# Four graph layers on one core: the front half rebuilt as two long pipelines with the edge work laid into them

## Chip, cores and metric

The kernel runs on one core of a Trainium2 chip. The metric is the device time of one execution in microseconds (us). One profiled execution gives the rows quoted below; its own time stands beside its span in the table of the section on the profile.

## What is computed

A graph with 50,000 nodes of 128 features (f32) and 12,500 edges, sorted by destination, goes through four layers; after each, the layer's result is added to its input and normalised over the features:

```
x = _layernorm(x + _L0_gnn_ref(x, ...))   # GCN: relu(gcn_conv(x, W1)), gcn_conv(., W2)
x = _layernorm(x + _L1_gnn_ref(x, ...))   # GINE: relu(x[src] + edge_attr) summed by dst, then an MLP
x = _layernorm(x + _L2_gnn_ref(x, ...))   # GAT with a softmax over edges, batch norm, relu
x = _layernorm(x + _L3_gnn_ref(x, ...))   # max-difference aggregation, two layer norms, FFN 128-512-128
```

In a `gcn_conv`, `out = segment_sum(norm * h[src], dst) + b` with self-loops, `deg` the number of edges that reach a node plus one, and `norm = rsqrt(deg[src]) * rsqrt(deg[dst])`.

## The kernel before

Nodes are padded to 98 groups of 512 (`GROUPS`), edges to 25 chunks of 512 (`CHUNKS`), which are 100 columns of 128 (`ECOLS`). Only nodes that some edge reaches differ from a dense computation. So each layer first treats every node as if it had no edges ("dense"), and then one row per destination (its last edge, `is_rep`) is computed again with the messages and kept behind the nodes in the same table, at row `NPAD` + slot. `node_map` in DRAM holds for each node the row that counts and its degree.

The phases run one after the other, each in a block with a barrier behind it:

- `setup_phase` loads matrices and indices. It broadcasts all 12,800 destinations to 128 partitions (`dst_bc`, 6.4 MB), compares neighbours into `same` (L378) and counts the run lengths with one scan of 12,800 columns (L380). `repeat_rows_phase` copies constant rows.
- `map_phase` lets GpSimd scatter 100 columns of (row, degree) into `node_map` (L491), 100 indirect DMAs, while VectorE and TensorE fold some matrices. Then the degrees are read back as the mask `alone` (L508, L515).
- `dense_front_phase` takes the 98 groups through the GCN and the GINE. Per group TensorE runs two 128x512 products (`Ma`, `Mb`, L649 and L650), eight products of 128 columns into `C`, a transpose of x1 (`T`), `F` (L1_W2), `E` (L1_W1), `H` (L2_W), a transpose of x2 and the sums `Gram`. VectorE adds biases and residuals (L751, L756, L763, L773), takes the statistics of both norms (L202), computes both norms' factors in one chain of 21 small instructions (`Norms.chain`) that are laid between the others, and applies the first (L280). GpSimd looks up 200 columns in `node_map` (L633) and gathers 200 columns of x (L637), which SyncE stores as `x_ends`.
- `edge_gcn1_phase`, `edge_gcn2_phase` and `edge_gine_phase` each take the 25 chunks through the edge part of the two layers; `edge_gcn2_phase` needs all of the first one's rows, since it gathers them, and `edge_gine_phase` all of the second one's.
- `edge_gat_phase`, `batch_norm_phase` and `back_phase` follow.

Each engine works through its own queue in order, and the order is written by hand: in a phase, every engine runs the same steps, and a stage with lag L treats group step - L (`MM1, MM2, NORM1, ... = 1, 2, 3, ...`). Waits on semaphores bind the engines. The looped phases are hardware loops of four steps (`run_steps`). All loads and stores of SyncE wait in its one queue; the indirect DMAs wait in GpSimd's.

Of the kernel before, what the change touches and what calls it, by code (L numbers as in the profile page):

```python
# [11 lines left out]
P = 128  # L12
# [162 lines left out]
NORM_LINKS = 8 + RSQRT_LINKS + 1  # L175


class Norms:

    def __init__(self, scope, count, last, masked=None):

        cols = count * TILES
        self.last = last
        self.masked = masked
        self.links = NORM_LINKS + (1 if masked else 0)
        self.stats = scope.ring("stats", 2, (P, cols, 6))
        self.work = scope.sb("norm_work", [P, 4, cols])  # L190
        self.result = scope.ring("norm_result", 2, (P, 3, cols))
        self.sem = scope.sem("norm_link")
        self.init = scope.sem("norm_init")

    def prepare(self, ve):
        for k in range(2):
            ve.memset(self.stats[k][:, :, :], 1.0).then_inc(self.init, 1)
        ve.wait_ge(self.init, 2)

    def take(self, ve, step, which, buf, chain):  # L200
        for j in range(TILES):
            last = ve.bn_stats(self.stats[step.offset % 2][:, which * TILES + j, :], tile(buf, j))  # L202
            if j < TILES - 1:
                next(chain, None)
        return last

    def chain(self, ve, step, measured):
        if isinstance(step.i, int) and step.i > self.last:
            return
        for sem, item in measured:  # L210
            if item:
                need(ve, sem, item)
                break
        base = step.i * self.links
# [1892 lines left out]
```

## Time and profile before

| | us |
|---|---|
| median of 3 runs | 3395.3 (3394.39 to 3409.43) |
| the profiled execution | 3395.33 |
| its span, first to last instruction | 3393.6 |
| setup and repeated rows | 0 to 92 |
| map and mask | 92 to 263 |
| dense front | 263 to 1155 |
| edge GCN 1, edge GCN 2, edge GINE | 1155 to 1306, to 1491, to 1722 |
| edge GAT and batch norm | 1722 to 1967 |
| back phase | 1967 to 3393.6 |

The stages are read from the first and last instructions of each phase in the timeline. In a table of windows, each engine's busy time is the union of its instructions in the window. In the timeline, the first number is the start of an instruction, the second how long it took; engines overlap an instruction with the next, so the distance from start to start tells what one costs when the engine is full.

### The profile page before, as it was taken

To read this page: it belongs to the slowest core of one execution; us is meant where nothing else is said; L and a number is where in the kernel's file an instruction comes from. 1 tells how busy PE (TensorE), PEld (TensorE's weight loads), DVE (VectorE), ACT (ScalarE), POOL (GpSimd) and SP (SyncE) were. 2 spreads that over 40 slices of the span, in tenths; PEclk is the share of its full clock that TensorE was granted. 3 is DMA by queue.
4 is the path that set the end of the run, shared out by engine and by line. 5 is a ranking of instruction groups with operands and counts; after the bars stand their busy time and mean duration, and the time that the engine had idled before them with its cause. 6 is when DMAs were issued, how large, how long until landed. Compare 5 with 4: busy or idle time off the path is not lost. (4 is left out here: it accounts for less than half of the span.)

```text
span 3393.6 us, 63667 instructions
## 1 busy us (share of the span) xinstructions
PE 2523.6 (74%) x15922; PEld 1968.0 (58%) x15922; DVE 2666.3 (79%) x10688; ACT 1718.5 (51%) x3730; POOL 1887.7 (56%) x2910
## 2 busy tenths in 40 slices
PE   0006999999999594326610959999999999999992
PEld 0004777777777473224510847776676777777771
DVE  5107888888888776979955779998998999999971
ACT  0003666666666473214410726666666666666661
POOL 0666555555655124637555066666665755455887
PEclk9999999999999796558955869999999999999996
DMA  3005666666666474645551222323222322223310
GB/s 118 1 1 143 215 216 213 212 216 211 216 213 207 137 210 118 165 123 150 145 150 42 77 98 79 108 95 96 92 97 86 104 93 78 85 91 96 92 47 22
DMA packets 376795, 420.51 MB, mean 124 GB/s; under 512 B 64753, under 2 KB 281744, under 8 KB 376171
## 3 DMA queue, kind: packets, MB, share of 16 engines
q1 hardware_dynamic: 342956, 366.33, 34.1%
q0 software_dynamic: 33600, 51.40, 6.2%
q8 instruction: 100, 1.64, 0.2%
q14 instruction: 139, 1.14, 0.1%
HBM read 224.45 MB, written 194.54 MB: 123 GB/s over the span
## 5 line engine op out<-in xcount | busy, mean ns | idle before, releaser
L1878 ACT ACTIVATE bk_g<-bk_G,sh_f_b_less 128x512 f32<-128x512 f32 x492 | 338.6, 688 | 383.9 <-PE bk_G L1818 375.8
L146 PE MATMUL bk_O<-sh_mats,bk_g 128*128 128x128 f32 x3936 | 523.3, 276 | 0.0
L146 PEld LDWEIGHTS bk_O<-sh_mats,bk_g 128*128 128x128 f32 x3936 | 482.7, 193 | 0.0
L1818 PE MATMUL bk_G<-bk_tT,sh_mats 128*128 128x512 f32 x984 | 470.3, 606 | 0.0
L1621 POOL TENSOR_TENSOR bk_rstd<-bk_chain_v,bk_power 128x16 f32<-128x16 f32 x132 | 403.7, 3058 | 10.3
L1818 PEld LDWEIGHTS bk_G<-bk_tT,sh_mats 128*128 128x128 f32 x984 | 163.8, 190 | 232.4 <-ACT bk_g L1878 161.0
L735 ACT ACTIVATE fr_x2h<-fr_pre,fr_norm_result 128x128 f32<-128x128 f32 x392 | 161.5, 482 | 227.9 <-DVE fr_norm_result L264 227.9
L649 PE MATMUL fr_Ma<-fr_xfm,sh_mats 128*128 128x512 f32 x196 | 110.5, 646 | 218.7 <-DMA fr_xfm<-in_x_fm 216.5
L1609 POOL TENSOR_TENSOR bk_chain_d<-bk_stats 128x16 f32<-128x16 f32 x132 | 32.5, 246 | 360.3 <-DVE bk_stats L1632 359.5
L1847 ACT ACTIVATE bk_x<-bk_x4p,bk_shift,bk_rstd 128x128 f32<-128x128 f32 x492 | 202.0, 491 | 36.1 <-POOL bk_shift L1623 36.1
L202 DVE BATCH_NORM_STATS2 fr_stats<-fr_pre 128x6 f32<-128x128 f32 x784 | 219.3, 288 | 0.0
L146 PE MATMUL bk_O<-sh_centre,bk_tT 128*128 128x128 f32 x984 | 193.4, 278 | 28.5 <-DVE bk_u L1896 27.8
L1911 DVE SCALAR_TENSOR_TENSOR bk_t1p<-bk_Y,bk_rstd,sh_fold_bias 128x128 f32<-128x128 f32 x492 | 137.8, 343 | 63.4 <-PE bk_Y L146 28.8
L146 PEld LDWEIGHTS bk_O<-sh_centre,bk_tT 128*128 128x128 f32 x984 | 150.5, 193 | 34.2 <-issue 31.7
L649 PEld LDWEIGHTS fr_Ma<-fr_xfm,sh_mats 128*128 128x128 f32 x196 | 29.7, 191 | 236.2 <-DMA fr_xfm<-in_x_fm 186.1
L146 PEld LDWEIGHTS fr_C<-sh_mats,fr_r1a 128*128 128x128 f32 x784 | 128.7, 195 | 48.6 <-issue 48.6
L1896 DVE SCALAR_TENSOR_TENSOR bk_u<-bk_O,bk_rstd,sh_ln_g 128x128 f32<-128x128 f32 x492 | 136.9, 342 | 25.0 <-POOL bk_shift L1623 23.1
L1855 ACT ACTIVATE bk_n<-bk_t1p,bk_rstd 128x128 f32<-128x128 f32 x492 | 156.4, 396 | 0.0
L146 PE MATMUL fr_C<-sh_mats,fr_r1a 128*128 128x128 f32 x784 | 153.2, 278 | 0.0
L146 PE MATMUL fr_C<-sh_mats,fr_r1b 128*128 128x128 f32 x784 | 153.0, 277 | 0.0
L633 POOL DMA_INDIRECT fr_got_src<-node_map,fr_idx_src x100 | 109.6, 1096 | 76.7 <-POOL fr_idx_dst L629 76.7
L1739 POOL DMA_INDIRECT bk_src_rows<-x2h,bk_src_idx x100 | 120.2, 1202 | 39.1 <-POOL bk_src_idx L1751 19.7
(377 smaller groups left out, 7573.2 us busy)
## 6 DMA issues: line engine op xcount, KB each, us to landing
bk_xh<-x2h SPq DMA_DIRECT2D x123, 512.0 KB, 3.9
x2h<-fr_x2h SPq DMA_DIRECT2D x98, 512.0 KB
fr_xfm<-in_x_fm SPq DMA_DIRECT2D x98, 256.0 KB, 3.7
fr_xin<-in_x SPq DMA_DIRECT2D x98, 256.0 KB, 4.5
h<-fr_h SPq DMA_DIRECT2D x98, 256.0 KB, 4.3
x<-fr_x SPq DMA_DIRECT2D x98, 256.0 KB, 2.1
out<-bk_x SPq DMA_DIRECT2D x98, 256.0 KB, 2.2
x_ends<-fr_x_ends SPq DMA_DIRECT2D x100, 128.0 KB, 4.7
```

What stands on the lines that cost most here:

```text
L146: last = pe.matmul(tile(out, j), tile(operand, j), matrix, start=(n == 0), stop=(n == len(pairs) - 1))
L202: last = ve.bn_stats(self.stats[step.offset % 2][:, which * TILES + j, :], tile(buf, j))
L649: pe.matmul(bMa[:, :], mat["L0_W1a"], xfm[it.slot][:, :], start=True, stop=True)
L735: last = act.activation(x2h[it.slot][:, j, X2:X2 + P], tile(pre2[it.slot], j), ACT.Identity, bias=shift, scale=rstd)
L1621: pool.tensor_tensor(rstd[:, 0:cols], v, self.power[:, 0:cols], ALU.pow).then_inc(self.sem, 1)
L1739: pool.indirect_dma_start(src_rows[it.slot][:, j, :], None, dram.x2h, bass.IndirectOffsetOnAxis(ap=src_idx[it.slot][:, j:j + 1], axis=0))\
L1818: pe.matmul(bG[k % BANKS][:, :], mat["F1" + "abcd"[k]], tT[it.slot][:, :], start=True, stop=True).then_inc(q["mmg"], 1)
L1847: last = act.activation(tile(x4[it.slot], j), tile(x4p[it.slot], j), ACT.Identity, bias=shift[:, j:j + 1], scale=rstd[:, LN3 + j:LN3 + j + 1])
L1855: last = act.activation(tile(n1[it.slot], j), tile(t1p[it.slot], j), ACT.Copy, scale=rstd[:, LN1 + j:LN1 + j + 1])
L1878: act.activation(g[k][it.slot][:, :], bG[k % BANKS][:, :], ACT.Gelu, bias=sh.f1_b_less[:, k:k + 1]).then_inc(q["gelu"], 1)
L1896: scaled = ve.scalar_tensor_tensor(out=tile(u, j), in0=tile(bO[it.slot], j), scalar=rstd[:, LN2 + j:LN2 + j + 1], in1=tile(sh.ln2_g_4, j), ...
L1911: scaled = ve.scalar_tensor_tensor(out=tile(t1p[it.slot], j), in0=tile(bY, j), scalar=rstd[:, LN0 + j:LN0 + j + 1], in1=tile(sh.fold_bias_ ...
```

## The change

`edge_gat_phase`, `batch_norm_phase` and `back_phase` stay as they are. What stands ahead of them becomes three blocks:

- `setup_phase` loads the destinations as 100 rows of 128 and counts with scans of 128 columns in each row, a scan over the 100 row ends, and a second scan of the rows that starts from what was carried over; a reversed pair of scans takes each run's degree to all its edges, so that `dst_root` is known here. `same` is written to DRAM as one row in bf16 and broadcast back (3.2 MB).
- `gcn_phase` first folds the matrices, and then takes 98 groups and 25 chunks, one behind the other, through the GCN's products (123 items, 129 steps). GpSimd scatters the map, looks up the 100 source columns only, and gathers the rows of x at both ends of each edge into the rings `xs` and `xd`. Since the GCN's sum commutes with its first product, the message of an edge is `xs * src_root * dst_root`, plus `xd / deg` at the last edge of a run; it is formed from the gathered rows in SBUF, transposed and scanned between the dense steps from `FIRST_EDGE` = 62 on, one chunk in 2.4 steps, and the result (`u_all`, 25 chunks in SBUF) feeds the edge items 98 to 122. `x_ends` is gone; one gathered side is stored as `x_own`.
- `gine_phase` takes the same 123 items through the GINE and `H` (137 steps). Beside steps 4 to 59 it does the second edge half of the GCN, one chunk in two steps, and beside steps 60 to 112 the gathers and scans of the GINE. Both norms' statistics are worked out for two groups at once (`PairNorms`), with the chunk's as a third set of columns.

All loops of the new phases are written out step by step instead of looping in hardware. The new norm is applied on ScalarE in both phases. The diff, cut to what matters here:

```diff
+                sp.wait_ge(fw_ready, 1)
+                sp.dma_start(dram.same_row.rearrange("a (t p) -> (a t) p", p=P), fw_half[:, :]).then_inc(fw_stored, 16)
+                sp.wait_ge(fw_stored, 16)
+                sp.dma_start(sh.same[:, :], dram.same_row.to_broadcast([P, EPAD])).then_inc(same_loaded, 16)
...
-                link(ve.tensor_tensor(sh.same[:, 1:EPAD], dst_bc[:, 1:EPAD], dst_bc[:, 0:EPAD - 1], ALU.is_equal))
-
-                link(ve.tensor_tensor_scan(count_bc[:, :], sh.same[:, :], ones_row[:, 0:1].to_broadcast([P, EPAD]),
-                                           0.0, ALU.mult, ALU.add))
...
+                link(ve.tensor_tensor_scan(part[:, :], fw[:, :], ones[:, :], 0.0, ALU.mult, ALU.add))
...
+                link(ve.tensor_tensor_scan(chain_rows[:, 0, 1:N + 1], flag_rows[:, 0, :], bSmall[0:1, 0:N], 0.0,
+                                           ALU.mult, ALU.add))
+                ve.nop().then_inc(chained, 1)
+                ve.wait_ge(carried, 1)
+                link(ve.tensor_copy(carry[:, 0:1], bSmall[0:N, 0:1]))
+                link(ve.tensor_tensor_scan(count[:, :], fw[:, :], ones[:, :], carry[:, 0:1], ALU.mult, ALU.add))
...
+        MM1, MM2, PRE, CHAIN, NORM, KEEP = 3, 4, 5, 7, 9, 10
+        STEPS = ALL + MM2 + 2
+        FIRST_EDGE = 62
...
+        def edge_step(k):
+            return FIRST_EDGE + 12 * k // 5
+
+        def edges_at(st, lag):
+            return [k for k in range(CHUNKS) if edge_step(k) + lag == st]
...
+                for t_ in range(N):
+                    pool.indirect_dma_start(dram.map, bass.IndirectOffsetOnAxis(ap=sh.rep_rows[:, t_:t_ + 1], axis=0),
+                                            sh.map_rows[:, t_, :], None, bounds_check=NPAD - 1,
+                                            oob_is_err=False).then_inc(q["scattered"], 16)
+                pool.wait_ge(q["scattered"], 16 * N)
+                for t_ in range(N):
+                    pool.indirect_dma_start(sh.src_map[:, t_, :], None, dram.map,
+                                            bass.IndirectOffsetOnAxis(ap=sh.src_cols[:, t_:t_ + 1], axis=0))\
+                        .then_inc(q["looked"], 16)
+                for k in range(CHUNKS):
+                    after(pool, q["msg_done"], k - 3)
+                    left(pool, own_stored, k)
                     for j in range(TILES):
+                        t_ = k * TILES + j
+                        for rows, cols in ((xs, sh.src_cols), (xd, sh.dst_cols)):
+                            pool.indirect_dma_start(rows[k % 4][:, j, :], None, dram.x,
+                                                    bass.IndirectOffsetOnAxis(ap=cols[:, t_:t_ + 1], axis=0))\
+                                .then_inc(landed[k % 4], 16)
...
+                        after(pe, q["relu1"], n - 1)
+                        pe.matmul(bMa[n % 2][:, :], mat["L0_W1a"], rows, start=True, stop=True)
+                        pe.matmul(bMb[n % 2][:, :], mat["L0_W1b"], rows, start=True, stop=True).then_inc(q["mm1"], 1)
+                    for k in edges_at(st, 2):
+                        pe.wait_ge(q["msg_done"], k + 1)
+                        after(pe, q["summed"], k - 1)
+                        transpose4(pe, bS[k % 2], msg[k % 2], sh.ident[:, :]).then_inc(q["src_T"], 1)
+                    n = st - MM2
+                    if 0 <= n < ALL:
+                        pe.wait_ge(q["relu1"], n + 1)
+                        after(pe, q["h2_out"], n - 1)
+                        product_nm(pe, bC[n % 2], [(r1a[n % 2], mat["L0_W2a"]), (r1b[n % 2], mat["L0_W2b"])])\
...
+                    if st == FIRST_EDGE - 1:
+                        edge_weights()
+                    n = st - PRE
+                    if 0 <= n < GROUPS:
+                        arrived(ve, xin_loaded, n)
+                        after(ve, q["x1_done"], n - 5)
+                        ve.tensor_tensor(pre1[n % 6][:, :], xin[n % 6][:, :], sh.b2_4[:, :], ALU.add)\
...
+                    for k in edges_at(st, 1):
+                        ve.wait_ge(q["scaled_done"], k + 1)
+                        arrived(ve, landed, k, 2 * TILES)
+                        after(ve, q["src_T"], k - 1)
+                        for j in range(TILES):
+                            c = k * TILES + j
+                            last = ve.scalar_tensor_tensor(out=tile(msg[k % 2], j), in0=xd[k % 4][:, j, :],
+                                                           scalar=sh.own_weight[:, c:c + 1], in1=tile(scaled[k % 2], j),
+                                                           op0=ALU.mult, op1=ALU.add)
+                            next(chain, None)
+                        last.then_inc(q["msg_done"], 1)
...
+        T1, MM3, MM4, PRE, CHAIN, NORM, T2, MMH, KEEP = 3, 4, 5, 6, 8, 10, 11, 12, 13
+        T_SRC, SCAN, T_SUM, PRE_E, NORM_E, KEEP_E = 4, 5, 6, 7, 10, 11
+        FIRST_GINE = 62
...
+        def gcn_at(st, lag):
+
+            c, odd = divmod(st - lag, 2)
+            return [c] if not odd and 0 <= c < CHUNKS else []
+
+        def gine_at(st, lag):
+
+            k, odd = divmod(st - FIRST_GINE - lag, 2)
+            return [k] if not odd and 0 <= k < CHUNKS else []
```

What this makes of the queues, at three places. First GpSimd, ahead of and in the dense groups (`map_*` and `fr_*` are tiles of the map and dense phases; `got` the looked-up entries):

```order
L487 COPY map_idx<-sh_rep_rows 128x4
L488 COPY map_rows<-shf_map_rows 128x8
L491 DMA node_map<-map_rows,map_idx 50176x2 x4
L435 UNCONDITIONAL_BRANCH
L105 ISA
L518 UNCONDITIONAL_BRANCH
L523 AFFINE_SELECT shf_alone<-shf_alone 128x4
L503 UNCONDITIONAL_BRANCH
L105 ISA
L611 UNCONDITIONAL_BRANCH
L614 MEMSET fr_x2h 128x4x4 x4
```

Now, in `gcn_phase` (`ga_*`), the whole of the map stands in one queue ahead of the first gather of x:

```order
L546 UNCONDITIONAL_BRANCH
L549 DMA node_map<-shf_map_rows,sh_rep_rows 50176x2 x100
L554 DMA shf_src_map<-node_map,sh_src_cols 128x2 x100
L563 DMA ga_xs<-in_x,sh_src_cols 128x128
L563 DMA ga_xd<-in_x,sh_dst_cols 128x128
```

The copies of indices are gone, the destination look-ups too, and no block ends between scatter, look-up and gather.

Second VectorE, where `edge_gcn2_phase` treated a chunk alone (`e_*`), around the scan:

```order
L202 BN_STATS e_stats<-e_pre 128x6
L840 SCALAR_TENSOR_TENSOR e_sums<-sh_same,e_sums,e_S 128x512
L254 SCALAR_TENSOR_TENSOR e_norm_result<-e_norm_work,e_norm_result 128x4
L248 TENSOR_TENSOR e_norm_work<-e_norm_result 128x4
L251 TENSOR_TENSOR e_norm_work<-e_norm_work 128x4
L254 SCALAR_TENSOR_TENSOR e_norm_result<-e_norm_work,e_norm_result 128x4
```

Now the same scan in an odd step of `gine_phase` (`gb_*`; `gb_pre` belongs to the dense group, `gb_pre_e` and `gb_w` to the chunk):

```order
L1013 TENSOR_TENSOR gb_pre<-gb_x,shf_l1b_4 128x512
L436 TENSOR_TENSOR gb_norm_work<-gb_norm_result 128x12
L1030 SCALAR_TENSOR_TENSOR gb_sums<-sh_same,gb_sums,gb_S 128x512
L439 TENSOR_TENSOR gb_norm_work<-gb_norm_work 128x12
L1036 TENSOR_TENSOR gb_pre_e<-gb_aux,shf_b_4 128x512
L442 SCALAR_TENSOR_TENSOR gb_norm_result<-gb_norm_work,gb_norm_result 128x12
L1041 TENSOR_TENSOR gb_w<-gb_A,gb_own 128x512
L436 TENSOR_TENSOR gb_norm_work<-gb_norm_result 128x12
L1047 SCALAR_TENSOR_TENSOR gb_pre_e<-gb_w,sh_dst_root,gb_pre_e 128x128
```

The chunk's scan and sums stand between the dense group's own two additions (L1013 and L1055), and each small instruction of the chain has a large one behind it.

Third TensorE in the dense groups, before (`fr_*`), one step from the transpose of x1 on:

```order
L138 MATMUL fr_T<-sh_ident,fr_x 128x128 x4
L146 MATMUL fr_F<-sh_mats,fr_r 128x128 x4
L670 MATMUL fr_E<-fr_x1T,sh_mats 128x512
L146 MATMUL fr_H<-sh_mats,fr_x2T 128x128 x4
L682 MATMUL fr_T<-sh_ident,fr_x2h 128x128 x4
L688 MATMUL fr_Gram<-fr_x2h 128x130 x4
L649 MATMUL fr_Ma<-fr_xfm,sh_mats 128x512
L650 MATMUL fr_Mb<-fr_xfm,sh_mats 128x512
```

Now, an even step of `gine_phase` beside a chunk (`gb_A` and `gb_S` are the chunk's transposes):

```order
L138 MATMUL gb_T<-sh_ident,gb_x 128x128 x4
L899 MATMUL gb_T<-sh_ident,gb_x2h 128x128 x4
L138 MATMUL gb_A<-sh_ident,gb_sums 128x128 x4
L138 MATMUL gb_S<-sh_ident,gb_rows 128x128 x4
L146 MATMUL gb_F<-sh_mats,gb_r 128x128 x4
L932 MATMUL gb_E<-gb_x1T,sh_mats 128x512
L146 MATMUL gb_H<-sh_mats,gb_x2T 128x128 x4
L944 MATMUL gb_Gram<-gb_x2h 128x130 x4
```

`Ma`, `Mb` and `C` have moved to the phase ahead, and both transposes stand in front of the products, followed by the chunk's two.

## Rows read from the trace of the kernel before

**Rows 1.** Windows: length, busy us of PE, PEld, DVE, ACT, POOL, clock, DMA share, GB/s.

```profile
0.00:92.00 92.00, 3.09 (x10) 2.36 (x10) 50.01 (x44) 0.00 (x0) 1.26 (x8) 1.00 0.35 108
92.00:263.00 171.00, 3.75 (x16) 3.48 (x16) 6.72 (x25) 1.92 (x2) 106.21 (x151) 1.00 0.06 3
263.00:1155.00 892.00, 812.39 (x5294) 649.55 (x5294) 757.64 (x3806) 545.57 (x1078) 490.10 (x804) 0.98 0.64 203
1155.00:1306.00 151.00, 129.99 (x800) 97.57 (x800) 100.56 (x225) 99.80 (x275) 31.93 (x25) 0.92 0.61 174
1306.00:1491.00 185.00, 49.45 (x200) 39.06 (x200) 157.77 (x812) 41.16 (x100) 100.82 (x125) 0.50 0.53 142
1491.00:1722.00 231.00, 144.06 (x750) 106.71 (x750) 199.34 (x802) 93.83 (x200) 134.60 (x150) 0.82 0.49 143
```

**Rows 2.** Timeline of the setup, and DMA issues with size and time to landing.

```profile
40.17 26.82 DVE L380 TENSOR_TENSOR_SCAN set_count_bc<-sh_same,set_ones_row 128x12800 f32<-128x12800 bf16 x1
...
set_dst_bc<-in_dst_row SPq DMA_DIRECT2D x1, 6400.0 KB, 18.3
```

**Rows 3.** GpSimd's indirect DMAs: ns min/median/max, first and last start; the mask's load.

```profile
L491 POOL DMA_INDIRECT node_map<-map_rows,map_idx x100: 973/976/1153, 93.5 to 241.5; - x100
...
252.76 0.37 SPq L508 DMA_DIRECT2D mask_deg<-node_map  x1
...
L633 POOL DMA_INDIRECT fr_got_dst<-node_map,fr_idx_dst x100: 952/958/1614, 266.2 to 1099.3; - x100
...
L1306 POOL DMA_INDIRECT g_gat_own<-x2h,e_h_rows x100: 940/944/1062, 1722.9 to 1847.5; - x100
```

**Rows 4.** Timeline of TensorE over one dense group.

```profile
704.25 1.12 PE L649 MATMUL fr_Ma<-fr_xfm,sh_mats 128*128 128x512 f32 x2 [0.33 <-DMA fr_xfm<-in_x_fm]
705.21 1.02 PE L650 MATMUL fr_Mb<-fr_xfm,sh_mats 128*128 128x512 f32 x2
...
708.45 1.06 PE L146 MATMUL fr_F<-sh_mats,fr_r 128*128 128x128 f32 x8
709.34 1.02 PE L670 MATMUL fr_E<-fr_x1T,sh_mats 128*128 128x512 f32 x2
710.20 1.05 PE L146 MATMUL fr_H<-sh_mats,fr_x2T 128*128 128x128 f32 x8
711.09 0.60 PE L682 MATMUL fr_T<-sh_ident,fr_x2h 128*128 128x128 f32 x4
711.53 1.06 PE L688 MATMUL fr_Gram<-fr_x2h 128*128 128x130 f32 x8
```

**Rows 5.** Timelines of VectorE in the dense front and in edge GCN 2.

```profile
707.90 0.68 DVE L751 TENSOR_TENSOR fr_xb<-fr_xin,shf_b 128x512 f32<-128x512 f32 x1
...
708.66 0.68 DVE L756 TENSOR_TENSOR fr_x1b<-fr_x,shf_l1b 128x512 f32<-128x512 f32 x1
...
712.95 0.29 DVE L202 BATCH_NORM_STATS2 fr_stats<-fr_pre 128x6 f32<-128x128 f32 x1
...
713.23 0.29 DVE L202 BATCH_NORM_STATS2 fr_stats<-fr_pre 128x6 f32<-128x128 f32 x1
...
1396.22 0.34 DVE L1061 SCALAR_TENSOR_TENSOR e_pre<-e_w,sh_dst_root,e_xob 128x128 f32<-128x128 f32 x1
...
1396.62 0.34 DVE L1061 SCALAR_TENSOR_TENSOR e_pre<-e_w,sh_dst_root,e_xob 128x128 f32<-128x128 f32 x1
...
1398.03 1.26 DVE L840 TENSOR_TENSOR_SCAN e_sums<-sh_same,e_sums,e_S 128x512 f32<-128x512 f32 x1
```

**Rows 6.** Timeline of ScalarE in the dense front.

```profile
715.28 1.65 ACT L735 ACTIVATE fr_x2h<-fr_pre,fr_norm_result 128x128 f32<-128x128 f32 x4 [2.90 <-DVE fr_norm_result L264]
716.83 0.67 ACT L704 ACTIVATE fr_r1a<-fr_Ma,sh_vcols 128x512 f32<-128x512 f32 x1
```

**Rows 7.** Timeline of TensorE in edge GINE, with its clock at either level.

```profile
1705.57 0.66 PE L1172 MATMUL e_T<-sh_ident,e_x2h 128*128 128x128 f32 x4 [1.44 <-ACT e_x2h L1244]
...
1710.11 1.12 PE L1172 MATMUL e_T<-sh_ident,e_x2h 128*128 128x128 f32 x4 [1.12 <-ACT e_x2h L1244]
```

More of the change, by code:

```diff
@@ new lines, in setup_phase @@
+        skip = s.sb("skip", [P, N])
+        ids = s.ring("ids", 3, (N, P), I32)
+        fw, bw, rep, part, count, ends, deg = (s.sb(n, [N, P]) for n in (
+            "fw", "bw", "rep", "part", "count", "ends", "deg"))
+        fw_half = s.sb("fw_half", [N, P], BF16)
+        ones, one = s.sb("ones", [N, P]), s.sb("one", [1, 1])
+        flags, carry = s.sb("flags", [N, 2]), s.sb("carry", [N, 2])
+        flag_rows, chain_rows = s.sb("flag_rows", [1, 2, N]), s.sb("chain_rows", [1, 2, N + 1])
@@ L641, in _, with gather @@
-                run_steps(pool, ECOLS, LOOK_KEEP, R, step)
+                def gather(table, e, k):
+                    for j in range(TILES):
+                        c = k * TILES + j
+                        pool.indirect_dma_start(rows[e % 4][:, j, :], None, table,
+                                                bass.IndirectOffsetOnAxis(ap=sh.src_row[:, c:c + 1], axis=0))\
+                            .then_inc(landed[e % 4], 16)
+                for c in range(CHUNKS):
+                    after(pool, q["src_T"], c - 3)
+                    gather(dram.h2, c, c)
@@ L743, in _ @@
                 norms.prepare(ve)
[L745 to L756 removed]
+                chain = iter(())
@@ new lines, in _ @@
+                    for c in gcn_at(st, SCAN):
+                        ve.wait_ge(q["src_T"], c + 1)
+                        after(ve, q["sum_T"], c - 1)
+                        start = 0.0
+                        if c > 0:
+                            ve.wait_ge(q["summed"], c)
+                            start = sums[(c - 1) % 2][:, GROUP - 1:GROUP]
+                        ve.tensor_tensor_scan(sums[c % 2][:, :], same(c), bS[:, :], start, ALU.mult, ALU.add)\
+                          .then_inc(q["summed"], 1)
+                        next(chain, None)
@@ L780, in step @@
[L780 to L787 removed]
+                    for c in gcn_at(st, PRE_E):
+                        ve.wait_ge(q["pre_e_done"], c + 1)
+                        norms.take(ve, c, 2 * TILES, pre_e[c % 2], chain).then_inc(q["measured_e"], 1)
@@ new lines, in _ @@
+                    for k in gine_at(st, 1):
+                        ve.wait_ge(q["msg_T"], k + 1)
+                        start = 0.0
+                        if k > 0:
+                            ve.wait_ge(q["msg_summed"], k)
+                            start = sums[(CHUNKS + k - 1) % 2][:, GROUP - 1:GROUP]
+                        after(ve, q["u_done"], k - 1)
+                        ve.tensor_tensor_scan(sums[(CHUNKS + k) % 2][:, :], same(k), bS[:, :], start, ALU.mult, ALU.add)\
+                          .then_inc(q["msg_summed"], 1)
+                        next(chain, None)
@@ L789, in _ @@
+                for _ in chain:
+                    pass
                 link = Link(ve, s.sem("link"), 0)
```

1501 lines of the change are left out of this document (633 added, 868 removed).

## The prediction

> **What bounds the kernel now.** The reader begins with the table of windows [rows 1], since no engine is the bound over the whole span. Up to 92 us only VectorE works (50.01 of 92 us), and TensorE not at all. From 92 to 263 us GpSimd alone does (106.21 of 171), issuing scatters; TensorE has 3.75 us. The dense front, 263 to 1155, is full: TensorE 812.39 of 892, VectorE 757.64. The next three stages are not: edge GCN 1 is held by TensorE (129.99 of 151), edge GCN 2 by VectorE (157.77 of 185) with TensorE at 49.45, and edge GINE by VectorE again (199.34 of 231). So of 1722 us ahead of the GAT, 263 have an empty TensorE, and in 416 more (1306 to 1722) TensorE works 193.5. The timelines [rows 4 to 7] then give what one step costs on each engine, which is what the new pipelines have to be summed from. GpSimd's rows [rows 3] say what a column of indirect DMA costs, and the change hangs on that more than on any product.
>
> **What a step costs.** All from start to start. TensorE [rows 4]: `Ma` 705.21 - 704.25 = 0.96 us, `E` 710.20 - 709.34 = 0.86, which I take for `Mb` too (same shape), `F` 0.89 for eight instructions, so `C` with sixteen 1.78, `H` 0.89, a transposed group 711.53 - 711.09 = 0.44, and `Gram`, eight instructions like `F`, 0.89. One dense group is 0.96 + 0.86 + 1.78 + 0.89 + 0.86 + 0.89 + 0.44 x 2 + 0.89 = 8.0 us; the stage took 892 / 98 = 9.1. VectorE [rows 5]: a 512-wide addition with one small chain instruction behind it 708.66 - 707.90 = 0.76, a block of statistics with a chain instruction 0.28, a product-and-add of 128 columns with one 0.40, a scan 1.26. ScalarE [rows 6]: a norm applied to four blocks 716.83 - 715.28 = 1.55, a 512-wide function 0.67. GpSimd [rows 3]: in the unrolled GAT 100 gathers start between 1722.9 and 1847.5, 124.6 / 99 = 1.26 us each.
>
> **Setup.** The 12,800-column scan (26.82 us [rows 2]) and the 6.4 MB broadcast ahead of it (18.3 us, 358 GB/s) go. In their place stands a 3.2 MB broadcast, 9 us at that rate, behind 2.7 MB of matrices and rows (8 us) that no longer have 6.4 MB ahead of them, and a first load, a store and a fixed part, some 2.5 us each. That makes 9 + 8 + 0.4 MB of map (1) + 7.5 = 25.5 us. The two-level scans on 100 partitions are some 40 instructions of 0.3 us and five turns through TensorE and lie under it. With the barrier the next block starts at 27 us, not at 92. Folding the matrices and repeating rows, some 20 us of VectorE, moves into `gcn_phase`, where it holds TensorE for 13 us and GpSimd not at all.
>
> **`gcn_phase`.** A dense step is 0.96 + 0.86 + 1.78 = 3.6 us on TensorE. VectorE has two additions and one block of statistics, 2 x 0.76 + 4 x 0.28 = 2.6, and 0.5 of leftover chain: 3.1. ScalarE has 1.55 + 3 x 0.67 = 3.6 at most, less where calls overlap. So TensorE sets the pace, and steps 3 to 61 end at 13 + 58 x 3.7 = 228 us. But `edge_weights` in step 61 waits for the look-ups, and they are behind the scatters in GpSimd's queue. The scatters cost (241.5 - 93.5) / 99 = 1.49 us each with their copies, of which 0.98 + 0.30 = 1.28 are without: 128 us. The scatter's last landing and the barrier took 252.76 - 242.5 = 10 us [rows 3], 9 without the barrier. The look-ups are 100 x 1.26 = 126. Together 263, so the whole pipeline stands for some 35 us. Then 200 gathers of x at 1.26 = 252 us follow in the same queue, and the chunks come every 10.1 us, which is 2.4 steps of 4.2 us. A step in that stretch costs VectorE 3.1 + (4 x 0.40 + 1.26) / 2.4 = 4.3 with the chain's leftovers used up, TensorE 3.6 + 0.44 / 2.4 = 3.8. That is an even race, and GpSimd wins it in the end, since from step 103 the dense items are over and a step needs only TensorE's 3.6. The gather of chunk 24 is issued at 263 + 252 = 515; the dense front's slower instructions (max 1614 ns against a median of 958 [rows 3]) I put at 4% of 378 us, 15: 530. Behind it come landing, weights, message, transpose and scan, 7 us, five and a half steps of TensorE, 19, and last store and barrier, 6. `gcn_phase` is 560 us and ends at 587.
>
> **`gine_phase`.** TensorE's dense step is 2 x 0.44 + 0.89 + 0.86 + 0.89 + 0.89 = 4.4 us, with two transposes of a chunk every second step 4.85. Beside the GCN's edges (53 steps) VectorE has per two steps six additions at 0.76, four products at 0.40, twelve blocks of statistics, half of them with a chain instruction (0.28, else 0.21), a scan of 1.2 and some paired chain instructions: 4.6 + 1.6 + 2.9 + 1.2 + 0.4 = 10.7, so 5.35 a step. VectorE is the bound there and the 53 steps take 284 us. The five steps between take TensorE's 4.5, 22 us. Beside the GINE's edges (47 steps) TensorE needs 4.85 and VectorE 4.7, but neither can be full: `bF` is one bank, so the products of `F` wait for the addition of the same step (L1055), and VectorE's scan waits for the transpose that TensorE issues ahead of `F`. Following both through two steps gives 10.3 to 11, so 5.3 a step, 249 us. The last 19 steps have no transposes of x1 and no `Gram`, VectorE's 3.5 leads, 66 us. Fill 6, the last item's way through norm, `H` and store 20. Sum 647 us, end at 1234.
>
> **The sum.** The GAT now begins at 1722 [rows 1] and would at 1234; what follows is the same code, 1671.6 us. Against the profiled execution's 3395.33, 3395.3 - 488 = 2907. The steps are summed as if every hand-over were free, and the dense front now shows 9.1 us where its fullest engine needs 8.0. I have put in the two couplings that I see; for the others I take 18 us, 1.5% of 1207. **2925 us.** The profiled execution stands at the runs' median (3395.3), so nothing is to be shifted. Bounds of the unknown: with GpSimd at 1.26 throughout, no coupling and no allowance it is 2907 - 15 - 21 - 20 = 2850. With the dense front's whole excess of 13% on the 647 us, 84, it is 2990.
>
> **Where a rule speaks against it.** GpSimd now writes its descriptors beside a busy VectorE, and in the dense front its instructions took up to 1614 ns where their median is 958 [rows 3]. The Trainium skill, SBUF — State Buffer, Who interferes with whom, states that VectorE and GpSimd share a pair of SBUF ports under an exclusive lock, and that a VectorE instruction with both inputs in SBUF contends with GpSimd's reads; its port section gives 3.1 us for a descriptor DMA that takes 0.62 alone. By that factor 400 columns would cost over a millisecond more; the trace shows 4% and the sum goes by that.
>
> **Rivals.** *The DMA engines are the bound.* A dense step of `gcn_phase` moves 1.05 MB, 283 GB/s at 3.7 us; with edges 1.38 MB in 4.3 us is 321. The dense front moved 203 GB/s at a share of 0.64 [rows 1], which scaled up is 317, and `dst_bc` came at 358 [rows 2]; but no stage has shown more than 216 with reads, stores and gathers mixed. If 216 were the ceiling, the step would be 4.9 us and with edges 6.4: 13 + 58 x 4.9 + 41 x 6.4 + 16 x 3.6 + 32 = 649, 89 more, and GCN edges in `gine_phase` (1.31 MB) 6.1 for 5.35, 40 more. That gives 2925 + 129 = 3054; with a ceiling half-way, 2990. *The lock.* If every column beside a busy VectorE cost the largest row, 1614 + 300 ns, for 300 columns, it is 0.65 x 300 = 195 more, 3120. *The clock, on the slower side.* TensorE's clock was 0.50 in edge GCN 2, where it was busy 49.45 of 185 us, and a transposed group took 1.12 us for 0.66 [rows 1, 7]. At 1.2 GHz `gcn_phase` would be 13 + 123 x 7.2 + 22 = 920 us and `gine_phase` 105 x 9.7 + 22 x 6.2 = 1155, 868 more, 3790. It decides from 488 / 868 = 56% of both phases at the low level. Against it: both phases keep TensorE busy for 85% of a step or more, and the dense front with 91% has 0.98. *It does not do what it says*: if the chunks were not covered by dense steps but came behind them, the three edge stages' 567 us would stay and only setup and map (about 200) be gained, 3190; the order of the queues speaks against it.
>
> **Chances.** The forecast's case (2850 to 2970) 0.62, DMA engines (2970 to 3060) 0.22, the lock (3060 to 3150) 0.07, uncovered edges 0.03, faster than 2850 by gaps that vanish 0.04, the clock 0.02. The range 2850 to 3050 leaves out less than 2 in 10. A measurement of this kernel tells apart about 0.5%, 17 us. Faster by more 0.98, within 0.005, slower 0.015.
>
> **What would show it.** The first instruction of the GAT near 1234 us. `gcn_phase` from 27 to 587, GpSimd issuing without a break but for the wait after the scatters, and a standstill of TensorE of about 35 us near 250 to 290 with a VectorE wait for the look-ups. In the stretch behind it 4.2 us a step. In `gine_phase` a VectorE busy to 95% in its first half, and TensorE's steps of 5.3 us in both. DMA shares near 0.9 with edges; were the share lower and TensorE waiting on loads, the DMA rival is right. The forecast is wrong if GpSimd's gathers cost other than 1.26 us beside full queues, or if an engine of a phase waits in a ring that I have counted as hidden.

## The result, and the profile after

The changed kernel takes 3013.35 us (median of 4 runs, 3011.43 to 3013.8), the kernel before 3398.87 (4 runs): a ratio of 0.8861, 95% interval 0.8838 to 0.8883. The profiled execution took 3013.8 us, its span is 3012.1. Forecast were 2925 and a range of 2850 to 3050. So 381.5 us were gained between the two profiled executions where 470 were forecast.

The table of windows after, with the columns of [rows 1]. The stages are the changed kernel's: dense steps of `gcn_phase`, its standstill, its steps with edges, its tail; `gine_phase` beside the GCN's edges, between, beside the GINE's, its tail; GAT; back. The end of `gcn_phase` and the fill of `gine_phase`, 583 to 634 us, have no row: TensorE is busy 25.41 of those 51 us, at a clock of 0.70.

```profile
27.00:254.00 227.00, 220.73 (x1229) 160.25 (x1230) 190.32 (x936) 188.89 (x396) 170.94 (x167) 1.00 0.89 272
254.00:305.00 51.00, 2.02 (x7) 0.71 (x5) 6.43 (x27) 0.00 (x0) 38.50 (x42) 0.56 0.07 9
305.00:475.00 170.00, 145.84 (x793) 106.61 (x794) 148.50 (x695) 139.12 (x325) 131.26 (x128) 0.92 0.93 303
475.00:583.00 108.00, 98.80 (x561) 72.40 (x560) 34.70 (x115) 79.39 (x213) 62.35 (x66) 0.97 0.60 147
634.00:958.00 324.00, 248.79 (x1601) 214.30 (x1600) 218.62 (x943) 195.71 (x432) 67.40 (x72) 0.86 0.55 165
958.00:1004.00 46.00, 42.68 (x319) 37.89 (x319) 33.99 (x171) 36.46 (x81) 8.55 (x9) 0.96 0.61 191
1004.00:1284.00 280.00, 241.80 (x1827) 212.41 (x1827) 212.51 (x891) 200.39 (x417) 87.19 (x91) 0.99 0.70 208
1284.00:1352.00 68.00, 60.54 (x422) 49.67 (x421) 54.40 (x291) 62.02 (x139) 0.00 (x0) 1.00 0.64 205
1352.00:1600.00 248.00, 83.66 (x632) 77.85 (x632) 147.54 (x810) 62.04 (x203) 96.07 (x100) 0.64 0.32 84
1600.00:3012.00 1412.00, 1291.15 (x8222) 986.35 (x8222) 1246.02 (x4166) 873.32 (x1873) 932.79 (x1547) 0.96 0.27 87
```

The dense steps of `gcn_phase` are full (TensorE 220.73 of 227 us). The row to stop at is 634 to 958: in a stage where VectorE was to be 95% busy it is at 218.62 of 324, TensorE at 248.79 with a clock of 0.86, and no engine and no transfer is near its limit. Something makes them wait for each other.

GpSimd's queue after, ns min/median/max with first and last start, against [rows 3]:

```profile
L549 POOL DMA_INDIRECT node_map<-shf_map_rows,sh_rep_rows x100: 966/972/1489, 28.1 to 162.7; - x100
L554 POOL DMA_INDIRECT shf_src_map<-node_map,sh_src_cols x100: 940/944/1444, 168.3 to 294.6; - x100
L563 POOL DMA_INDIRECT ga_xd<-in_x,sh_dst_cols x100: 940/944/1589, 297.1 to 556.2; - x100
L873 POOL DMA_INDIRECT gb_rows<-x,sh_src_row x100: 939/944/1457, 992.7 to 1232.9; - x100
L1144 POOL DMA_INDIRECT g_gat_own<-x2h,e_h_rows x100: 940/947/1062, 1357.7 to 1483.0; - x100
```

Start to start: scatters (162.7 - 28.1) / 99 = 1.36 us, look-ups 1.276, the 200 gathers (556.2 - 295.8) / 199 = 1.31 (the first starts at 295.8), the GAT's 1.27. `gcn_phase` is this queue from its first scatter to its last gather, as forecast.

The ring of waits in `gine_phase` is seen in one pair of steps. Timeline, all engines: start, us, engine, line, operation and tiles, and in brackets the idle time before and its releaser.

```profile
693.45 0.60 PE L138 MATMUL gb_S<-sh_ident,gb_rows 128*128 128x128 f32 x4
694.09 1.28 DVE L1030 TENSOR_TENSOR_SCAN gb_sums<-sh_same,gb_sums,gb_S 128x512 f32<-128x512 bf16 x1 [1.78 <-PE gb_S L138]
695.84 0.69 ACT L977 ACTIVATE gb_r<-gb_E,sh_vcols 128x512 f32<-128x512 f32 x1 [0.45 <-PE gb_E L932]
696.43 1.64 ACT L461 ACTIVATE gb_x1e<-gb_pre_e,gb_norm_result 128x128 f32<-128x128 f32 x4
698.17 0.69 DVE L1036 TENSOR_TENSOR gb_pre_e<-gb_aux,shf_b 128x512 f32<-128x512 f32 x1 [2.74 <-ACT gb_x1e L461]
700.96 0.68 DVE L1055 TENSOR_TENSOR gb_pre<-gb_F,gb_pre 128x512 f32<-128x512 f32 x1
701.79 2.05 PE L146 MATMUL gb_F<-sh_mats,gb_r 128*128 128x128 f32 x8 [3.32 <-DVE gb_pre L1055]
703.63 1.91 PE L932 MATMUL gb_E<-gb_x1T,sh_mats 128*128 128x512 f32 x2
705.33 1.92 PE L146 MATMUL gb_H<-sh_mats,gb_x2T 128*128 128x128 f32 x8
709.39 0.60 PE L138 MATMUL gb_S<-sh_ident,gb_rows 128*128 128x128 f32 x4
710.03 1.28 DVE L1030 TENSOR_TENSOR_SCAN gb_sums<-sh_same,gb_sums,gb_S 128x512 f32<-128x512 bf16 x1 [2.82 <-PE gb_S L138]
```

Follow it once round, from scan to scan, 15.94 us for two steps. `pre_e` has two buffers, so L1036 of a chunk waits until ScalarE has normed the chunk two before it (`x1e`, L461). That norm stands in ScalarE's program behind the relu of `E` (L977), so behind TensorE's `E` and `F`. `F` waits for L1055 (one bank), L1055 stands behind L1036 on VectorE, and the source transposes for the next scan stand behind all of them on TensorE. Of this loop VectorE's 2.74 us are a bare wait for a buffer. The 3.32 us in which TensorE stands then cost a second time: `F`, `E` and `H` behind it ran at the lower clock, 2.05, 1.91 and 1.92 us, where they take 1.06, 1.02 and 1.05 at full clock. Four of the largest waits of that stage (us in total, times, longest):

```profile
PEld gb_F L146 <- issue: 79.8, 22, 5.7
PE gb_F L146 <- DVE gb_pre L1055: 75.2, 22, 5.5
DVE gb_pre_e L1036 <- ACT gb_x1e L461: 60.4, 22, 2.9
DVE gb_sums L1030 <- PE gb_S L138: 40.8, 18, 3.0
```

### The profile page after: what moved, and what is told of

It is laid out like the page before. It is cut to its first block and busy times, and to the rows that moved or that the text cites. A ratio compares the mean times of both kernels' runs of the same rounds, so it can differ in the third digit from the quotient of the medians.

```text
span 3012.1 us, 55329 instructions
## 1 busy us (share of the span) xinstructions
PE 2464.0 (82%) x15731; PEld 1938.4 (64%) x15731; DVE 2328.8 (77%) x9169; ACT 1848.5 (61%) x4097; POOL 1623.8 (54%) x2261
## 5 line engine op out<-in xcount | busy, mean ns | idle before, releaser
L1459 POOL TENSOR_TENSOR bk_rstd<-bk_chain_v,bk_power 128x16 f32<-128x16 f32 x132 | 403.9, 3060 | 10.3
L1656 PEld LDWEIGHTS bk_G<-bk_tT,sh_mats 128*128 128x128 f32 x984 | 164.0, 190 | 234.9 <-ACT bk_g L1716 162.7
L146 PE MATMUL gb_F<-sh_mats,gb_r 128*128 128x128 f32 x984 | 153.4, 305 | 121.9 <-DVE gb_pre L1055 121.7
L873 POOL DMA_INDIRECT gb_rows<-x,sh_src_row x100 | 95.7, 957 | 244.9 <-DVE gb_msg L1020 114.1
L146 PEld LDWEIGHTS gb_F<-sh_mats,gb_r 128*128 128x128 f32 x984 | 136.2, 214 | 134.1 <-issue 132.1
L873 POOL DMA_INDIRECT gb_rows<-h,sh_src_row x100 | 94.5, 945 | 203.7 <-PE gb_S L138 178.5
L461 ACT ACTIVATE gb_x2h<-gb_pre,gb_norm_result 128x128 f32<-128x128 f32 x492 | 201.7, 488 | 0.0
L146 PE MATMUL ga_C<-sh_mats,ga_r1b 128*128 128x128 f32 x984 | 196.2, 282 | 0.0
L146 PE MATMUL ga_C<-sh_mats,ga_r1a 128*128 128x128 f32 x984 | 195.8, 282 | 0.0
L146 PEld LDWEIGHTS ga_C<-sh_mats,ga_r1a 128*128 128x128 f32 x984 | 162.5, 198 | 46.6 <-issue 46.1
L977 ACT ACTIVATE gb_r<-gb_E,sh_vcols 128x512 f32<-128x512 f32 x123 | 84.3, 685 | 174.9 <-PE gb_E L932 174.9
L146 PEld LDWEIGHTS gb_H<-sh_mats,gb_x2T 128*128 128x128 f32 x984 | 138.3, 204 | 65.9 <-issue 65.2
L1144 POOL DMA_INDIRECT g_gat_own<-x2h,e_h_rows x100 | 96.1, 961 | 154.0 <-DVEq L1251 123.8
```

The costliest lines, as they stand in the source:

```text
L146: last = pe.matmul(tile(out, j), tile(operand, j), matrix, start=(n == 0), stop=(n == len(pairs) - 1))
L461: last = act.activation(out(j), tile(in_, j), ACT.Identity, bias=shift[:, c:c + 1], scale=rstd[:, c:c + 1])
L873: pool.indirect_dma_start(rows[e % 4][:, j, :], None, table, bass.IndirectOffsetOnAxis(ap=sh.src_row[:, c:c + 1], axis=0))\
L977: act.activation(r3[n % 2][:, :], bE[:, :], ACT.Relu, bias=vcol["L1_b1"]).then_inc(q["relu3"], 1)
L1144: pool.indirect_dma_start(tile(hs, t), None, halves, bass.IndirectOffsetOnAxis(ap=h_rows[:, t:t + 1], axis=0))\
L1459: pool.tensor_tensor(rstd[:, 0:cols], v, self.power[:, 0:cols], ALU.pow).then_inc(self.sem, 1)
```

## The experiments

All are edits of the changed kernel but one, which is named. Theory R is the ring above. Its rivals are that the scan's wait for the transposes holds the step, that memory does, or that the clock is only a by-product.

**A third buffer for `pre_e`.**

```diff
-        pre_e, x1e = s.ring("pre_e", 2), s.ring("x1e", 2)
+        pre_e, x1e = s.ring("pre_e", 3), s.ring("x1e", 2)
...
-                        after(ve, q["x1e_done"], c - 1)
+                        after(ve, q["x1e_done"], c - 2)
```

> One size changed in the changed kernel: pre_e of gine_phase has three buffers, not two, and VectorE's L1036 waits for the norm of chunk c-3 instead of c-2. Theory R (a ring of waits: L1036 stands 2.7 us behind ScalarE's norm of pre_e, which stands behind the relu of E, which stands behind F, which stands behind L1055, which stands behind L1036; and TensorE's clock falls in the standstill): the 44 steps between 634 and 964 us took 7.49 us each; without the wait VectorE's own 10.3 to 10.7 us per two steps lead, 5.2 to 5.35 a step, TensorE's clock there goes from 0.83 to above 0.95, and 50 steps give back 105 to 115 us: 2900 to 2910. Rival Q (VectorE's scan, waiting for the source transposes, holds the pair of steps): the wait moves to L1030 and the step stays above 6.8 us, 2980 or more. Rival M (memory: the loads of x1 are late at 173 GB/s with many small descriptors beside the gathers): nothing changes, 3013.

2907.72 us (2904.88 to 2909.18), 105.6 less than the changed kernel and 0.8565 of the kernel before (0.855 to 0.8579). A window of its same stage, and its largest waits on TensorE's `F` there:

```profile
634.00:860.00 226.00, 212.00 (x1616) 186.55 (x1615) 219.28 (x950) 194.73 (x432) 73.98 (x72) 1.00 0.77 235
...
PE gb_F L146 <- DVE gb_pre L1055: 14.0, 22, 2.3
```

VectorE is now 219.28 of 226 us busy, TensorE's clock 1.00, the wait at L1036 gone, and two steps take 5.28 + 5.18 = 10.46 us between starts of `E`. Where the changed kernel needed 324 us for 943 instructions of VectorE, this one has 950 in 226. The DMA engines moved 235 GB/s without holding anything, so memory was not it. Theory R is shown.

**Filling TensorE's standstill.** It takes the clock out and leaves the wait.

```diff
+                    for c in gcn_at(st, PRE_E):
+                        pe.wait_ge(q["summed"], min(c + 2, CHUNKS))
+                        for _ in range(28):
+                            pe.transpose(tile(bS, 0), sh.ident[:, :], sh.ident[:, :])
                     n = st - MM4
```

> The changed kernel with 28 extra transposes of the identity into a bank that nobody reads at that time, put in front of F in each of gine_phase's 25 steps in which VectorE waits for the norm of pre_e. Nothing else is changed, and the wait stays. It fills TensorE's standstill of 3.3 us with 28 x 0.11 = 3.1 us of work. Theory R1 (the lower clock is a part of the price by itself: F, E and H took 2.05, 1.91 and 1.92 us behind the standstill for 1.06, 1.02 and 1.05): those come back to full clock, up to 3.7 us in each of the pairs that took 15.9, some 50 to 90 us in all: 2925 to 2965. Rival R2 (the wait alone makes the ring, the clock only moves time from one wait into another): 3005 to 3015. Where the filler is longer than the standstill (the pairs of 14.1 us and less) it costs up to 3 us each, 30 at most.

2977.39 us (2974.96 to 2981.53), 36 less with 700 instructions more. That is neither the 2925 to 2965 of the theory nor the 3005 to 3015 of its rival: the clock has a price of its own, and a smaller one than expected. The filler and the two products behind it, from its timeline:

```profile
700.29 3.22 PE L921 MATMUL gb_S<-sh_ident 128*128 128x128 f32 x28
703.78 1.13 PE L146 MATMUL gb_F<-sh_mats,gb_r 128*128 128x128 f32 x8 [0.27 <-DVE gb_pre L1059]
704.75 1.02 PE L936 MATMUL gb_E<-gb_x1T,sh_mats 128*128 128x512 f32 x2
```

The clock is 1.00 between 634 and 930 us (0.85 in the changed kernel), and two steps take 7.97 + 5.29 = 13.26 us, where the changed kernel's 44 steps from 634 to 964 us took 7.49 each, 14.98 for two. So of the 14.98 - 10.46 = 4.52 us that the missing buffer cost in a pair, 1.72 were the lower clock and 2.80 the wait, if the filler itself held nothing up: in the rows it ends 0.27 us before `F` may start. The wait of VectorE for the norm is still there, 62.3 us in 23 times between 634 and 930 us. The GAT began 43 us earlier; the total shows 36 because the back phase became 8 us longer, on which more below. The Trainium skill, TensorE: Matmul & The Clock Gate, HAM oscillation — how this bites in real kernels, describes a loop whose waits for a DMA take the clock down in each round, and advises to restructure the loop so that TensorE stays supplied. Here the wait is for another engine. These runs agree: work put into the gap gave 43 us, removing the gap 104.

**ScalarE's norm ahead of its relu.** Two buffers again, another link of the ring.

```diff
+                    for c in gcn_at(st, NORM_E):
+                        ...
                     n = st - MM3
                     if 0 <= n < ALL:
                         act.wait_ge(q["mm3"], n + 1)
                         ...
-                    for c in gcn_at(st, NORM_E):
-                        ...
```

> The changed kernel with two pre_e buffers as it was, but ScalarE's norm of pre_e stands ahead of the relu of E of the same step, not behind it. Theory R (L1036 waits for this norm, and it stands behind the relu of E): the norm ends 1.1 us earlier (relu 0.59, wait for E 0.45), so each pair of steps beside the GCN's edges gets at least 1.1 us shorter, 25 pairs, 28 us, and up to 40 us more if the shorter standstill leaves TensorE's clock up: 2945 to 2986. Rival (the norm waits for its chain of statistics, not for the relu, or the later relu holds F as long): within 5 us of 3013.

2981.76 us (2980.12 to 2984.63), 31.6 less: the slow end of the expected range, the 28 us of the shorter wait and a little more. VectorE's wait at L1036 is 33.6 us (21 times, longest 1.6) between 640 and 930 us. The clock there is 0.88, so the shorter standstill did not keep it up: behind one of 2.18 us `F` and `E` took 1.83 and 1.91 us. The relu is a link of the ring, as read from the timeline.

**The edge transposes first.** On top of the third buffer, the block with the transposes of sums, source rows, own rows and messages (`bA`, `bS`) moves ahead of `T1` and `T2` in TensorE's step.

> Three pre_e buffers and, besides, TensorE's edge transposes (sums or own, and source or message) moved ahead of the two dense transposes in each step of gine_phase. Theory: in the stretch beside the GINE's edges (11.34 us per two steps) the loop is L1055, F, E, H, Gram, T, T, S, scan, statistics, message, L1055, and two transposed groups of 0.44 us leave it: 10.5 per two steps, 47 steps x 0.43 = 20 us less than the run with three buffers alone, about 2885. Rival (TensorE or VectorE is full there, and the order does not matter): the same time as with three buffers alone within 5 us.

2884.43 us (2881.42 to 2885.22), 23.3 less than with three buffers. In the changed kernel's stretch beside the GINE's edges the scan at L1068 waits for `bS` behind both dense transposes; timeline:

```profile
1107.79 1.06 PE L944 MATMUL gb_Gram<-gb_x2h 128*128 128x130 f32 x8
1108.69 0.60 PE L138 MATMUL gb_T<-sh_ident,gb_x 128*128 128x128 f32 x4
1109.12 0.60 PE L899 MATMUL gb_T<-sh_ident,gb_x2h 128*128 128x128 f32 x4
1109.56 0.60 PE L138 MATMUL gb_S<-sh_ident,gb_msg 128*128 128x128 f32 x4
...
1110.20 1.28 DVE L1068 TENSOR_TENSOR_SCAN gb_sums<-sh_same,gb_sums,gb_S 128x512 f32<-128x512 bf16 x1 [2.44 <-PE gb_S L138]
```

With the block first, the same place of this run:

```profile
990.62 1.06 PE L944 MATMUL gb_Gram<-gb_x2h 128*128 128x130 f32 x8
991.52 0.60 PE L138 MATMUL gb_S<-sh_ident,gb_msg 128*128 128x128 f32 x4
991.95 0.60 PE L138 MATMUL gb_A<-sh_ident,gb_own 128*128 128x128 f32 x4
992.39 0.60 PE L138 MATMUL gb_T<-sh_ident,gb_x 128*128 128x128 f32 x4
```

`S` starts 0.90 us behind the start of `Gram`, not 1.77, and two steps take 5.29 + 5.18 = 10.47 us for 11.34, 0.87 less: the two transposed groups of 0.44 that left the loop. Over 47 steps that is 20 us; two steps beside the GCN's edges became quicker too, 10.28 us for 10.46.

**Edges of `gcn_phase` later.** TensorE gets 12 more dense steps to do while GpSimd is at the look-ups.

```diff
-        FIRST_EDGE = 62
+        FIRST_EDGE = 74
...
-            return FIRST_EDGE + 12 * k // 5
+            return FIRST_EDGE + 2 * k
```

> The changed kernel with the GCN's edges in gcn_phase beginning in step 74, not 62, one chunk every second step, so that TensorE has 12 more dense steps of 3.50 us to do while GpSimd is at the look-ups. In the changed kernel TensorE stood still from 254 to 305 us. Theory G (GpSimd's queue of 400 columns sets the end of gcn_phase): the last gather stays at 556 us and TensorE's last product at 583, TensorE waits later instead, 3005 to 3018. Rival T (TensorE's own steps set the end, and the standstill is lost time): 12 x 3.50 = 42 us less, 2971.

3000.77 us (2997.65 to 3004.18), 12.6 less and a little below the 3005 to 3018 of theory G. Its gathers, and its last products of `C`:

```profile
L563 POOL DMA_INDIRECT ga_xd<-in_x,sh_dst_cols x100: 940/944/1591, 298.6 to 557.6; - x100
L146 PE MATMUL ga_C<-sh_mats,ga_r1b x984: 274/275/423, 44.4 to 572.8; 128*128 128x128 f32 x197
```

GpSimd ends at 557.6 us for 556.2. TensorE's standstill fell from 59 us to 20 (a start of `Ma` 62.74 and 23.46 us behind the last, less a step of 3.50), and the 39 us came back as waits for gathers. What was gained are 10 us of tail (582.8 to 572.8): the last chunk is now laid three steps nearer to its own products, 3 x 3.50. The last gather stayed where it was and rival T's 42 us did not come, so theory G holds, with that tail as a part that it did not name.

**Fewer columns on GpSimd.** The 100 gathers of the destinations' own rows become 25 plain loads of as many bytes, of other rows. The kernel leaves out the right own rows, so only its time says something.

```diff
-                        for rows, cols in ((xs, sh.src_cols), (xd, sh.dst_cols)):
-                            pool.indirect_dma_start(rows[k % 4][:, j, :], None, dram.x,
...
+                        pool.indirect_dma_start(xs[k % 4][:, j, :], None, dram.x,
...
+                        sp.dma_start(xd[k % 4][:, :, :], chunk_of(dram.x, k, 0)).then_inc(own_loaded[k % 4], 16)
```

> The changed kernel, with the 100 gathers of the destinations' own rows in gcn_phase replaced by 25 plain loads of as many bytes, so these rows are not the right ones: GpSimd has 100 columns fewer, 1.31 us each, and the bytes stay. Theory GT (GpSimd's queue and TensorE's steps end gcn_phase almost together, so either alone is worth little): GpSimd ends at 425 us instead of 556, TensorE from step 62 (316 us) on needs 41 steps at 3.9 and 26 at 3.5 to 3.6, 254, and ends at 570, not 583: 13 us less, 2995 to 3004. Rival G (GpSimd alone): its 130 us come off, 2883. Rival M (the DMA engines, at 0.93 of their time between 305 and 475 us, hold the steps): 3005 to 3015.

2982.36 us (2980.81 to 2990.23), 31 less where 13 was the estimate and 130 the rival's. TensorE's last `C` is at 552.5 us for 582.8. Its steps with edges took 3.50 to 4.8 us and those behind them 3.50 to 3.95: they were a little quicker than my 3.9 and 3.6, because hardly a gather was awaited any more. The last gather was issued at 505.6 us, not at 425, since GpSimd now waited for the stores that free `xd` (74.9 us).

With both edits:

> The same plain loads for the destinations' own rows, and the edges from step 74 on. Late edges alone took 12 us off. Theory GT: with GpSimd 130 us earlier the steps 74 to 128 are TensorE's, 50 at 3.9 with edges and 5 at 3.5, 212 from 318, 530 instead of 583: 53 us less than the changed kernel, 2955 to 2970. Rival: 3001, as with late edges alone, if something else (DMA, VectorE) holds the steps with edges.

2943.74 us (2939.82 to 2944.82), 69.6 less, where 53 (2955 to 2970) were expected; last `C` at 512.9 us, not 530. Alone the edits gave 12.6 and 31.0, together 69.6. In the changed kernel the gathers hold the end of `gcn_phase` at 582.8 us, 27 us behind the last of them. With fewer columns the steps themselves hold it at 552.5 us, their standstill of 59 us included, so 131 us less on GpSimd are worth 30. And the 39 us that late edges take off the standstill count only when the gathers no longer hold the end: 69.6 - 31.0 = 38.6. Neither edit is worth its length until the other is made.

**Three edits together.**

> Three edits together: three pre_e buffers, edge transposes first, the GCN's edges from step 74. Alone or in pairs they gave 2884.4 (the first two) and 12.6 us (the third). They lie in different phases, so they add: 2872. Rival: the late edges' gain is eaten where gine_phase now begins closer to the last stores, 2884.

2874.26 us (2873.15 to 2875.67), 0.8461 of the kernel before (0.8446 to 0.8475) and 139 less than the changed kernel: the gains add up as expected (2872). It is the fastest version of these.

**The back phase, whose code the change leaves as it is.** It got 17 us shorter: from the first to the last load of its `x2h` 1272.4 us before (1966.0 to 3238.4), 1255.3 after (1601.4 to 2856.7). In the kernel before TensorE stops three times for nothing that the profile shows:

```profile
2321.45 1.11 PE L138 MATMUL bk_N<-sh_ident,bk_n 128*128 128x128 f32 x4 [3.43 <-issue]
...
2457.10 0.65 PE L138 MATMUL bk_N<-sh_ident,bk_n 128*128 128x128 f32 x4 [3.27 <-issue]
...
2592.42 0.65 PE L138 MATMUL bk_N<-sh_ident,bk_n 128*128 128x128 f32 x4 [3.44 <-issue]
```

Some 3 to 4 us behind each of the three starts comes another such stop, of 1.21, 1.04 and 2.12 us; together the six are 14.5 us, of the 17. The changed kernel has none of them. The kernel with the filler has three (3.10, 2.61 and 2.96 us) at the same distances into the phase, within 7 us, and its back phase took 1263.4. I tried whether the place in TensorE's program decides, with 128 empty instructions put ahead, once in the kernel before (at the dense front), once in the changed one (at `gcn_phase`).

> The kernel before with 128 empty instructions in TensorE's program ahead of the dense front (TensorE has nothing to do there until 263 us). The question is the back phase, whose code the change does not touch: from the first to the last load of its x2h it takes 1272.4 us in the kernel before and 1255.2 in the changed one; in the kernel before TensorE stops there three times for 3.3 to 3.4 us at the start of a group, for nothing that the profile shows. Theory I (the supply of TensorE's instructions: where the pieces of its program end against the group's work decides): moving the program by 128 instructions moves or takes away the stops, 1255 to 1268 us for the back phase, and the whole up to 17 us less. Rival (the stops come from data or transfers of the back phase): 1272 again, with the three stops at the same groups.

3392.4 us against 3394.09 of the kernel before beside it (ratio 0.9981 to 1.0004), 1272.4 us for the phase, and the three stops (3.18, 3.00 and 3.04 us) at 2321.27, 2456.67 and 2592.41.

> The changed kernel with 128 empty instructions at the head of TensorE's program in gcn_phase, which cost up to 4 us there. Theory I: the back phase, 1255.2 us in the changed kernel and in all variants but the filler (1263.4 with 700 more instructions on TensorE), may get stops like those of the kernel before, 1255 to 1272. Rival: 1255.2 again.

3014.06 us, 1255.1 for the phase, no stop. So 128 instructions ahead move nothing in either, and 700 in the filler's case came with the stops. The stops stand at the same groups in the kernel before and in its copy with 128 empty instructions, and change between programs that differ by more. That they come from the supply of instructions stays a guess: the runs neither show nor exclude it.

## Why the forecast came out as it did

By its steps:

- **Setup**: 27 us forecast, the first scatter starts at 28.1. Right.
- **`gcn_phase`, dense**: 3.7 us a step, measured 3.50. TensorE alone sets it, and a DMA share of 0.89 did not hold it.
- **Standstill at `edge_weights`**: forecast 35 us, measured 59. The look-ups came 5 us later (scatters 1.36 us, not 1.28), the dense steps ended a little earlier, and the way from the look-ups through weights, first gather, message and transpose, which I had left out, is 19 us (297.8 to 316.9). As the late edges showed, hardly any of it was on the path.
- **The gathers**: last one at 27 + 530 = 557 us forecast, 556.2 measured. Right, and with 1.31 us each so is the allowance of 4%. The 41 steps behind the standstill took 4.46 us each, not 4.2.
- **End of `gcn_phase`**: 587 forecast. TensorE was done at 583, but `gine_phase` issues its first load at 594.8: store, the mask's last step (584.9) and barrier took 12, not 6. +8 us.
- **`gine_phase` beside the GCN's edges**: forecast 290 us with its fill, measured 387 (594.8 to 981.9). These are the 53 steps up to 981.9 us, 375 us or 7.1 each, and 12 us of fill for 6. **This is the step that failed, +97.** "VectorE is the bound there" was summed as busy time of one engine. The sum itself was right: with a third buffer the pair takes 10.46 us for my 10.7, and the same 53 steps 270 us, so the ring cost 105. What it left out is that `pre_e`'s two buffers close a ring through all three engines. The forecast named rings as its risk, and followed `bF`'s and the scan's; `pre_e`'s could have been read in the code from the wait on `x1e_done` and the place of `NORM_E` in ScalarE's step.
- **Between the edges**: 22 us forecast, 22 measured, 4.41 a step.
- **Beside the GINE's edges**: 249 forecast for 47 steps, 264 measured (1003.9 to 1267.7), +15. The mechanism was right (transposes, `F`, scan in one loop), the size was off: I had 10.3 to 11 us for two steps and took 10.6; it is 11.34, as both dense transposes lie in the loop.
- **Tail**: 86 forecast, 90 measured (1267.7 to 1357.7), +4. Its last 14 steps took 3.2 us for 3.5, but from the last `E` to the GAT it was 28 us, not 20.
- **GAT and back**: "the same code, 1671.6 us", measured 17 less, of which 14.5 are the six stops of TensorE in the kernel before; what causes them the profile does not show.
- **The allowance** of 18 us for hand-overs was there beside these, so it counts off: 8 + 97 + 15 + 4 - 17 - 18 = 89, and 2925 + 89 = 3014, the profiled execution's time.

The time lies in the range, but it lies where I had put the DMA rival (2970 to 3060), and that rival's mechanism is not what happened. It is also above 2990, the most that the forecast gave to couplings it did not see. The range was wide enough for another reason, so that the time falls into it is luck as far as `gine_phase` goes. That rival's ceiling of 216 GB/s fell at once: 303 GB/s over 170 us with gathers, loads and stores mixed, at a DMA share of 0.93, and many of the steps there took 3.50 us. **The lock** did not show at its price either. Between 306 and 470 us, with VectorE busy 142.62 of 164, a gather took 1.33 us from start to start; between 490 and 555, with VectorE busy 19.69 of 65, it took 1.25. The look-ups took 1.29 beside a busy VectorE (66.25 of 80 us, 170 to 250) and 1.25 with it at rest (256 to 293); the rival had 1.91. The DMA engines were busier in the slower stretches too, so these 0.04 to 0.09 us, 12 in all 200 gathers, are the most that VectorE can have cost. The Trainium skill, SBUF — State Buffer, Who interferes with whom, states that VectorE and GpSimd share a pair of ports under an exclusive lock, and that a VectorE instruction with both inputs in SBUF contends with GpSimd's reads. The trace would allow such a block now and then: the longest gather took 1.59 us for a median of 0.94, 0.65 more, and a 512-wide addition takes 0.69. It shows nothing near the 3.1 us that the forecast took from the Trainium skill. **The clock rival** was wrong as a price for both phases (0.92 to 1.00 in their other rows but the standstill's; 0.70 in the 51 us between them) and right as a mechanism in one: 25 pairs x 1.72 = 43 us. **Edges not covered** did not happen: TensorE's dense products run beside every chunk.

## What to carry to other kernels

When a schedule is summed by the fullest engine, list each ring of buffers with the step in which a buffer is filled, the step in which it is freed, and what stands ahead of the freeing instruction on its engine; if one time round takes longer than the fullest engine's work for it, the ring is the bound, and one more buffer (2 KB a partition here) was worth 105 us. Two chains that end near each other, here at 582.8 and 552.5 us, hide each other's cost: what one of them is shortened by counts only down to the other. TensorE, waiting 3.3 us in each round, paid again in its clock, so a small wait has to be costed with what follows it.

## What the runs showed of the hardware

- The lower clock came behind standstills of 3.3 us on TensorE, with the norm first also behind one of 2.2, and not in the loop whose standstills were 1.4 (beside the GINE's edges, clock 0.99). At the lower level `F`, `E` and `H` took 1.9 to 2.05 us for 1.0 to 1.06.
- GpSimd issued 400 indirect DMAs from 28 to 557 us, with one wait of 4.7 us behind the scatters. A look-up took 1.25 us from start to start with VectorE at rest and 1.29 with it 83% busy; a gather took 1.25 with VectorE 30% busy and 1.33, 7% more, with it 87% busy; a scatter took 1.36.
- The 16 DMA engines sustained 303 GB/s over 170 us of row gathers (512 bytes), loads and stores, with a 20 us window (360 to 380) at 339, and 329 over the same 170 us with plain loads for half the gathers; the page of the kernel before shows 216 at most.
- Three stops of TensorE of 3.0 to 3.4 us, in a phase whose code did not change, stand at the same places in two nearly equal programs and are absent in others. Up to 17 us of a difference between two kernels can lie in code that neither touches.
